# Prologue of a fused recommender tower: W1 products of the second clique first, half of the cross sums beside the first moments, table pieces read in place

**Profile.** One profiled execution on the slowest core, in us unless ns is written; L12 is line 12 of the kernel. 1 busy time (PEld: TensorE's weight loads), 2 busy tenths in 40 slices (PEclk: granted clock), 3 DMA queues, 4 the chain that ended last, 5 costly groups with the idle time before them and its releaser, 6 DMA issues.

```text
span 174.3 us, 3409 instructions
## 1 busy us (share of the span) xinstructions
PE 158.4 (91%) x1348; PEld 149.1 (86%) x1348; DVE 94.0 (54%) x310; ACT 70.8 (41%) x152; POOL 93.3 (53%) x95
## 2 busy tenths in 40 slices
PE   6955999999308999999999999999999999999995
PEld 6945998568308999998999999999999999999983
DVE  4297823989999369999998900391680000000000
ACT  2137483002400539441346930235880135692022
POOL 4778777777778777777777777777000000000000
PEclk9995699999995899999999999999999999999999
DMA  5977000100000000000000000000000000000000
GB/s 125 374 164 231 12 14 13 15 17 15 12 11 11 11 15 13 13 19 11 11 15 11 11 15 15 13 15 15 4 4 0 0 4 0 0 4 0 0 0 4
DMA packets 6364, 5.41 MB, mean 31 GB/s; under 512 B 3398, under 2 KB 5818, under 8 KB 6220
## 3 DMA queue, kind: packets, MB, share of 16 engines
q1 hardware_dynamic: 3532, 3.74, 6.9%
q0 software_dynamic: 2816, 1.45, 5.0%
HBM read 5.18 MB, written 0.00 MB: 30 GB/s over the span
## 4 chain that ended last, share of the span: by engine, by line
PE 83%; DVE 7%; DMA 6%; SPq 1%; ACT 1%; issue 1%
PE ring_ps L802 30%; PE z_ps L827 24%; DMA tab<-in_tbl_dram 6%; PE ring_ps L729 5%; PE h_ps L863 5%; PE ring_ps L766 4%; PE h_ps L875 3%; PE z_ps L742 3%; PE h_ps L858 2%; DVE coef L650 2%; DVE feat L607 2%; DVE diag L593 1%; PE ring_ps L715 1%; PE ring_ps L875 1%; PE z_ps L884 1%; DVE feat L568 1%
## 5 line engine op out<-in xcount | busy, mean ns | idle before, releaser
L333 POOL DMA_INDIRECT rows_sb<-in_tbl_dram,ids_sb x88 | 92.4, 1051 | 28.0 <-issue 26.5
L802 PE MATMUL ring_ps<-diag,feat 128*109 128x108 f32 x512 | 54.1, 267 | 7.0 <-DVE diag L593 6.6
L802 PEld LDWEIGHTS ring_ps<-diag,feat 128*109 128x109 f32 x512 | 52.7, 183 | 8.1 <-issue 8.1
L350 ACT COPY mom<-ring_ps 109x448 f32<-109x448 f32 x32 | 17.0, 532 | 27.7 <-PE ring_ps L802 27.3
L607 DVE TENSOR_TENSOR feat<-feat 128x728 f32<-128x728 f32 x32 | 28.1, 910 | 0.1
L827 PE MATMUL z_ps<-mom,coef_x 91*128 91x128 f32 x208 | 23.9, 275 | 0.0
L827 PEld LDWEIGHTS z_ps<-mom,coef_x 91*128 91x128 f32 x208 | 23.5, 192 | 0.0
L593 DVE TENSOR_TENSOR diag<-feat,mask 128x416 f32<-128x416 f32 x32 | 17.7, 585 | 0.1
L568 DVE STREAM_TRANSPOSE feat<-rows_sb 128x416 f32<-128x416 f32 (+2 forms) x12 | 7.3, 641 | 16.9 <-PE ring_ps L802 11.0
L351 ACT COPY mom<-ring_ps 64x416 f32<-64x416 f32 x32 | 15.9, 497 | 0.2
L650 DVE TENSOR_TENSOR coef<-coef,ring_ps 128x91 f32<-128x91 f32 (+6 forms) x62 | 12.4, 277 | 3.7 <-PE ring_ps L766 3.6
(11 more groups left out here) (104 smaller groups left out, 153.9 us busy)
## 6 DMA issues: line engine op xcount, KB each, us to landing
feat<-in_L_rec_W_dram SPq DMA_DIRECT2D x1, 1664.0 KB, 7.4
rows_sb<-in_tbl_dram,ids_sb POOLq DMA_INDIRECT x88, 2.3
wt<-in_W_top_dram SPq DMA_DIRECT2D x2, 512.0 KB
tab<-in_tbl_dram SPq DMA_DIRECT2D x4, 125.0 KB
w_sb<-in_L_rec_W_dram SPq DMA_DIRECT2D x1, 338.0 KB
ids_sb<-in_ids_dram SPq DMA_DIRECT2D x1, 52.0 KB, 2.1
bias_in<-in_L_rec_b_dram SPq DMA_DIRECT2D x2, 0.5 KB
dense_sb<-in_dense_ctx_dram SPq DMA_DIRECT2D x1, 32.0 KB, 6.9
```

Source lines behind the costliest of these rows:

```text
L333: nc.gpsimd.indirect_dma_start(rows_sb[:, t, f * K:(f + 1) * K], None, tables[f], bass.IndirectOffsetOnAxis(ap=ids_sb[:, t, f:f + 1], axis ...
L350: nc.scalar.copy(samples(mom_x[:, c]), src[0:ROWS, x0:x0 + C + 1])
L802: last = nc.tensor.matmul(into[0:ROWS, b, 0:COLS * QUADS], feat[:, t % 2, c, s, 0:ROWS], diag[:, t % 2, s].rearrange("p l q -> p (l q)"), ...
```

**Old kernel.**

| | before |
|---|---|
| time, median of 3 (lowest, highest) | 175.27 us (174.93, 176.26) |
| the profiled execution: time, span | 176.24 us, 174.3 us |
| mean granted TensorE clock | 0.961 |
| busy of TensorE, VectorE, ScalarE, GpSimd | 158.4, 94.0, 70.8, 93.3 us |
| first own product, first other product, first moment of tile 0, of tile 1 | 18.50, 27.66, 53.14, 81.72 us from the span's start |
| TensorE busy in 13.84 to 28.00, granted clock | 12.55 us of 14.16, 0.76 |
| TensorE busy in 44.80 to 53.10 | 1.66 us of 8.30 |
| VectorE: one `diag_of` and one `products_of` on the chain; one `choose` | 0.50, 0.83; 0.75 us |
| TensorE: one `group_rows`, one `pick_rows` | 1.30, 0.36 us |

**Reference program.**

```
# BATCH 512, 26 fields, K = 32; H1 = H2 = 128; all float32
e = stack([tbl_f[ids[:, f]] for f in range(26)], axis=1)        # 512 x 26 x 32
x1 = einsum('bik,bjk,hij->bhk', e, e, W1) + b1[None, :, None]
x2 = einsum('bik,bjk,hij->bhk', x1, e, W2) + b2[None, :, None]
z = sum(concatenate([x1, x2], axis=1), axis=-1)                 # 512 x 256
h = concatenate([z, dense_ctx], axis=1)                         # 512 x 272
h = maximum(h @ W_top1 + b_top1, 0)                             # 512 wide
h = maximum(h @ W_top2 + b_top2, 0)                             # 256 wide
y = h @ W_top3
```

**Patch.** The biases b1 and b2 are loaded ahead of the four tables. 12 warm-up matmuls become 4. The first two bf16 pieces of a table are no longer written by copies: the matmul reads the upper halves of the float32 words of `tab` and `rest`, which now lie in the diagonals' second buffer. The own products of the second clique come first, then those of the first clique in turn with the first half of the other products; the sums of the second half (banks 5 to 9) stand between tile 0's products of the second clique, and its last bank between its moments. `choose` stands between the diagonals and products of tile 0's first clique. Sums of up to three fields are one instruction. Most memsets stand ahead of the one-hot compares; all turned banks are evicted by ScalarE, those of the second table after tile 0's moments; the dense input is transposed after them.

```
         coef = sb("coef", [P, FIELDS, CW])
         stack = sb("stack", [P, C, 2, HALF])
-        coef_room = sb("coef_x", [P, 2 * C * P])
-        coef_x = coef_room[0:PAIRS, :].rearrange("r (c l h) -> r c l h", c=2, l=C)
+        coef_x = sb("coef_x", [PAIRS, 2, C, P])
...
-        piece = mom16[:, at:at + PIECES * NH * U * P].rearrange("p (x j w) -> p x j w", x=PIECES, j=NH)
-        tab = sb("tab", [P, NH, U * P])
-        rest = coef_room[:, 0:NH * U * P].rearrange("p (j w) -> p j w", j=NH)
-        chosen = stack[:, :, :, :].rearrange("p l c r -> p (l c r)")[:, 0:2 * BATCH].rearrange(
-            "p (n s) -> p n s", n=2)
+        last_piece = mom16[:, at:at + NH * U * P].rearrange("p (j w) -> p j w", j=NH)
+        room = diag[:, 1].rearrange("p b l q -> p (b l q)")
+        NT = NH * U * P
+        tab = room[:, 0:NT].rearrange("p (j w) -> p j w", j=NH)
+        rest = room[:, NT:2 * NT].rearrange("p (j w) -> p j w", j=NH)
+        chosen = room[:, 2 * NT:2 * NT + 2 * BATCH].rearrange("p (n s) -> p n s", n=2)
+
+        upper = lambda ap: ap.bitcast(BF16)[:, :, 1::2]
+        pieces = [upper(tab), upper(rest), last_piece]
         picked = sb("picked", [P, NH, TILES, BL])
...
-        WARM = 12
+        WARM = 4
...
-        own_banks = [range(f, min(f + OWN_PER_BANK, FIELDS)) for f in range(0, FIELDS, OWN_PER_BANK)]
-
...
-        other_banks = [in_turn[n:n + OTHER_PER_BANK] for n in range(0, FIELDS, OTHER_PER_BANK)]
+
+        own_banks = [range(f, min(f + OWN_PER_BANK, (c + 1) * C)) for c in (1, 0)
+                     for f in range(c * C, (c + 1) * C, OWN_PER_BANK)]
+        OWN_HALF = len(own_banks) // 2
+        other_banks = [range(c * C + a, c * C + min(a + OTHER_PER_BANK, C)) for c in range(2)
+                       for a in range(0, C, OTHER_PER_BANK)]
+        OTHER_HALF = len(other_banks) // 2
+        other_ps = [*h_ps, *h_ps, h_ps[0], h_ps[1], h_ps[0], *z_ps, h_ps[1]]
...
-        turn_ps = spare[0:FIRST] + 2 * spare + [ring[n % 4] for n in range(len(turn_banks) - LATE)]
...
+        turn_ps = [*ring[2:4], *ring] + [*h_ps, *ring[0:2]] + [*ring[2:4], *h_ps, ring[0]]
...
             with nc.allow_non_contiguous_dma(reason="a few hundred biases"):
                 sp.dma_start(w2_nat, w2).then_inc(s_w2, 16)
                 sp.dma_start(w1_sb[:, :, :], w1).then_inc(s_w1, 16)
+                sp.dma_start(bias_in[:, 0:1], b1.rearrange("(p a) -> p a", a=1)).then_inc(s_w1, 16)
+                sp.dma_start(bias_in[:, 1:2], b2.rearrange("(p a) -> p a", a=1)).then_inc(s_w1, 16)
                 for j, f in enumerate(HOT):
                     sp.dma_start(tab[0:TP, j, :], tables[f].rearrange("(p w) k -> p (w k)", p=TP)).then_inc(s_tab, 16)
-                sp.dma_start(bias_in[:, 0:1], b1.rearrange("(p a) -> p a", a=1)).then_inc(s_w1, 16)
-                sp.dma_start(bias_in[:, 1:2], b2.rearrange("(p a) -> p a", a=1)).then_inc(s_w1, 16)
                 sp.dma_start(dense_sb[:, :, :], dense_ctx.rearrange("(t p) f -> p t f", p=P)).then_inc(s_dense, 16)
...
-            act.wait_ge(s_tab, 16 * NH)
-            nc.scalar.copy(piece[0:TP, 0], tab[0:TP, :, :]).then_inc(s_piece, 1)
...
-                if n == 4:
-                    act.wait_ge(s_rest, 1)
-                    nc.scalar.copy(piece[0:TP, 1], rest[0:TP, :, :]).then_inc(s_piece, 1)
-            act.wait_ge(s_picked_pe, NH)
-            nc.scalar.copy(picked[:, :, :, :].rearrange("p j t b -> p (j t b)"), h_ps[1][:, :]).then_inc(s_picked, 1)
-            copy_turned(0, EARLY)
+            copy_turned(0, 1)
+            copy_picked(0)
+            copy_turned(1, 2)
+            copy_picked(1)
+            copy_turned(2, 4)
+            copy_picked(2)
+            copy_turned(4, EARLY)
+            copy_picked(3)
             for t in range(TILES):
                 if t == 1:
                     copy_turned(LATE, len(turn_banks))
+                    act.wait_ge(s_dense_pe, 1)
+
+                    act.wait_ge(s_gap, 1)
+                    for u in range(TILES):
+                        last = nc.scalar.copy(denseT[0:DENSE, u].rearrange("d (b q) -> d q b", q=QUADS),
+                                              dense_ps[0:DENSE, u * P:(u + 1) * P].rearrange("d (q b) -> d q b", q=QUADS))
+                    last.then_inc(s_denseT, 1)
                     act.wait_ge(s_w1s, 1)
                     act.wait_ge(s_top, 96)
                 if t >= 1:
...
                 for c in range(2):
                     copy_ones(t, c)
...
             for h in range(2):
                 dve.wait_ge(s_split, h + 1)
                 nc.vector.tensor_copy(ids_h[:, h], ids_i[:, h]).then_inc(s_pick_c, 1)
+            nc.vector.memset(cross_l[:, :, :], 0.0)
+            nc.vector.memset(bsum[:, :], 0.0)
+            nc.vector.memset(mom_l[:, :, :], 0.0)
+            nc.vector.memset(denseT[:, :, :], 1.0)
+            nc.vector.memset(feat[:, 0, :, :, PAIRS:LIN], 0.0).then_inc(s_gap, 1)
             dve.wait_ge(s_pick_c, 3)
...
-
-            dve.wait_ge(s_piece, 1)
-            nc.vector.tensor_tensor(rest[0:TP, :, :], tab[0:TP, :, :], piece[0:TP, 0],
-                                    ALU.subtract).then_inc(s_rest, 1)
             for c in range(2):
...
-            dve.wait_ge(s_w1s, 7)
+            dve.wait_ge(s_w1s, 6)
             nc.vector.tensor_copy(cross_l[:, 0:C, 0:C],
                                   cross[:, 0, WRAP:WRAP + C, :].rearrange("m i l -> m l i")).then_inc(s_w1s, 1)
-            dve.wait_ge(s_dense_pe, 1)
-            for t in range(TILES):
-
-                last = nc.vector.tensor_copy(
-                    denseT[0:DENSE, t].rearrange("d (b q) -> d q b", q=QUADS),
-                    h_ps[0][0:DENSE, t * P:(t + 1) * P].rearrange("d (q b) -> d q b", q=QUADS))
-            last.then_inc(s_denseT, 1)
-            dve.wait_ge(s_piece, 2)
-            nc.vector.tensor_tensor(piece[0:TP, 2], rest[0:TP, :, :], piece[0:TP, 1],
-                                    ALU.subtract).then_inc(s_piece, 1)
+
+            dve.wait_ge(s_tab, 16 * NH)
+            nc.vector.tensor_tensor(rest[0:TP], tab[0:TP], pieces[0][0:TP], ALU.subtract).then_inc(s_piece, 1)
+            dve.wait_ge(s_piece, 1)
+            nc.vector.tensor_tensor(pieces[2][0:TP], rest[0:TP], pieces[1][0:TP], ALU.subtract).then_inc(s_piece, 1)
 
...
                     diag_of(t, 0, g)
                     products_of(t, 0, g)
+                    if t == 0:
+                        choose(g)
                 fields_of(t, 1)
...
                 repeat_of(t, 1)
                 for g in range(CHUNKS):
                     products_of(t, 1, g)
-
-            done = 0
-            for n, fs in enumerate(other_banks):
+                    if t == 0 and g >= 1:
+                        for n in ADDS_BESIDE[g]:
+                            add_other(n)
+
+
+            ADDS_BESIDE = [[], [5, 6, 7], [8], [9]]
+            added = 0
+
+            def add_other(n):
+
+                nonlocal added
+                c, a = divmod(other_banks[n][0], C)
+                cnt = len(other_banks[n])
                 dve.wait_ge(s_other_pe, n + 1)
...
-                    done += 1
-                if n < NH:
-                    choose(n)
-
-            def copy_turned(first, end):
-
-                for n in range(first, end):
-                    group, rows, dst = turn_banks[n]
-                    if not on_act[n]:
-                        dve.wait_ge(s_ct_pe, n + 1)
-                        nc.vector.tensor_copy(dst, turn_ps[n][0:rows, 0:len(group) * P]).then_inc(s_ct_dve, 1)
+                dve.wait_ge(s_own, OWN_HALF * (1 + n // OTHER_HALF))
+                got = other_ps[n][:, 0:cnt * CROSS].rearrange("h (f u l) -> h f u l", f=cnt, u=C)
+                table = coef[:, (1 - c) * C:(2 - c) * C, c * PAIRS:(c + 1) * PAIRS].rearrange("h l r -> h r l")
+
+                def at(r, f_cnt, d_step, d_cnt):
+                    one = table[:, r, :]
+                    return bass.AP(one.tensor, one.offset, [list(one.ap[0]), [1, f_cnt], [d_step, d_cnt], list(one.ap[1])])
+
+
+                parts = [(at(a, cnt, C, ND), got[:, :, WRAP:, :])]
+                if a >= WRAP:
+                    parts.append((at(C - 1 + a, cnt, C - 1, WRAP), got[:, :, 0:WRAP, :][:, :, ::-1, :]))
+                else:
+                    for k in range(cnt):
+                        down = min(WRAP, a + k)
+                        if down:
+                            parts.append((at(C - 1 + a + k, 1, C - 1, down),
+                                          got[:, k:k + 1, WRAP - down:WRAP, :][:, :, ::-1, :]))
+                        if down < WRAP:
+                            parts.append((at((C - 1) * (down + 1) + C + a + k, 1, C - 1, WRAP - down),
+                                          got[:, k:k + 1, 0:WRAP - down, :][:, :, ::-1, :]))
+                for k, (dst, src) in enumerate(parts):
+                    if k <= 1 and added:
+                        dve.wait_ge(s_add, added)
```

(168 more changed lines are left out.)

5 lines of the change are left out of this document (removed).

**Estimate beforehand.** TensorE was taken to bound the kernel, busy in 158.4 of 174.3 us, with gaps in the prologue. Terms: 175.3 - 4 - 8 - 2 + 1.5 = 162.8 us, range 159.8 to 166.8.

**Effect.** Change in run time: -6.1%.

| | before | after |
|---|---|---|
| time, median (lowest, highest) | 175.1 us of 4 runs (174.38, 176.26) | 164.48 us of 4 runs (163.79, 165.65) |
| the profiled execution: time, span | 176.24, 174.3 us | 165.65, 163.5 us |
| mean granted TensorE clock | 0.961 | 0.979 |
| first own product | 18.50 us | 12.82 us |
| first moment of tile 0 | 53.14 us | 39.50 us |

The ratio is 0.9394, 95% interval 0.9319 to 0.947: 10.6 us faster. The profiled execution of the kernel after is the slowest of its four: the three others have spans of 162.0 to 162.8 us and mean granted clocks of 0.989 to 0.990.

A forecast was written before the change was run, and what follows sets the result against it.

The forecast's parts named there:

- The first own product at 14.5 us, 4 us gained: Prologue: no table-piece copy, biases ahead of the tables and 8 fewer warm-up matmuls start own products at about 14.5, not 18.50 us.
- the low clock of that stretch only to move: TensorE's low clock in the stretch from 13.84 us was expected to move earlier, not to go; no size given.
- The stretch from there to tile 0's moments 26.5 instead of 34.6 us, 8 us gained: First own product to tile 0's moments: half the sums behind the features and picking beside them fill TensorE's 6.6 us standstill.
- the forecast's 25 us of work: TensorE's work from first own product to moments: own 9.1, other 7.1, groups 5.2, turned 2.5, folds 1.4 us.
- 2 us from the low clock behind the standstill: Tile 0's first 64 moment records take 8.80 us where the next 64 take 6.29; 2 us of that return.
- 1.5 us given back, by waits for the sums in the second clique's moments, the evictions and the dense transposes: About 1.5 us lost to sum waits within the second clique's moments, the second table's eviction after them, and dense transposes.
- The gathers of the last tile end some us before it begins: At the last tile, its gathers were said to end some us before its start; no exact size given.

**Why the prediction was nearly right, and where it was not.**

The prediction was 162.8 us, range 159.8 to 166.8; measured were 164.48. That the total came within 1.7 us is in part luck: 2.2 us more were gained than forecast, and 3.9 us more given back. The main cause of the 10.6 us is that tile 0's moments begin at 39.50 instead of 53.14 us, 13.6 us earlier. With only the second half of the cross products and sums put back ahead of the features, these moments began at 47.76 us and the kernel took 169.75 us, 5.3 more. With the biases landing late again and 12 warm-up matmuls they began at 45.33 us and it took 166.5 us, about 2.0 more by the medians, with intervals that overlap. The two costs don't add up to the gain: in both profiled executions tile 1's later start had no low clock behind it, which gave 3.2 us back.

**The first own product at 14.5 us, 4 us gained: under-sized.** It started at 12.82 us, 5.7 earlier. The biases were there when the one-hot compares ended at 10.71 us, so nothing waited for them. With them late again and 12 warm-up matmuls, the own products waited 2.14 us, until 16.99 us; the 1.5 us from there to the 18.50 of before go with the rest of the change (no copy of the table piece, the dense transposes moved behind), which wasn't tried alone. In the kernel before the biases weren't yet what held the own products: VectorE was done with them at 15.80 us, and TensorE transposed until 18.50. I had also expected the low clock of that stretch only to move; it went (0.76 from 13.84 to 28 us before, 1.00 from 13 to 27 us after). Ten transposes of W2 took 2.40 us at it before, 14 took 1.88 us after, about 1 us of the missing 1.7 as an estimate from these rows.

**The stretch from there to tile 0's moments 26.5 instead of 34.6 us, 8 us gained: right.** It took 26.68 us, 7.96 less. TensorE is busy for 24.98 us of it, as the forecast's 25 us of work had it; its longest idle time is 1.70 us.

**2 us from the low clock behind the standstill: right, a little small.** The 128 records of tile 0 took 12.59 instead of 15.09 us, 2.5 less.

**1.5 us given back, by waits for the sums in the second clique's moments, the evictions and the dense transposes: the step that failed.** 5.4 us were given back in the profiled execution. TensorE waited for no sum there. Where the time went was the start of tile 1, which the prediction did not look at. The contraction of tile 0 ends near 65.9 us, but tile 1 starts at 67.75 us: TensorE waits 1.87 us there, where it had waited only 0.41 us before. With the small items (dense transposes 0.43 us, a last bank 0.31) 2.2 us are lost by its start, and the low clock behind it (mean granted clock 0.57 from 67.75 to 75.60 us) makes the period to tile 2 31.4 instead of 28.2 us, 3.2 lost. The sum closes: 5.7 + 8.0 + 2.5 - 2.2 - 3.2 = 10.8 us, the difference of the spans (174.3 - 163.5).

**"The gathers of the last tile end some us before it begins": wrong as a reassurance.** Before, the last row was used at 123.38 us and tile 3 began at 138.0 us, 14.6 us of slack. With the change that row came no earlier (124.70 us), but TensorE did: tile 3 begins at 127.2 us, and of the 2.5 us left VectorE needs about 1.8. With the fold's additions left out and no low clock behind tile 1, tiles 2 and 3 began at 97.08 and 126.49 us behind standstills of 1.02 and 1.06 us, and the time was 165.36 us, no gain. With three unread gathers more the kernel took 167.45 us, 3.0 more. So the low clock at tile 1 hides a second limit about 0.7 us beneath it (127.2 against 126.5 us). From tile 3's start to the end TensorE needs 36.3 us, so that limit puts the span at 162.8 us, an estimate from these rows. The three other executions of the changed kernel have spans of 162.0 to 162.8 us: they fit a kernel that the gathers hold at tiles 2 and 3, but no trace of them shows it.

**What holds tile 1.** The chain names the gathers, whose last row lands at 65.85 us, but VectorE itself was free only at 65.74 us, because the fold's 84 additions (7.33 us) stand ahead of tile 1's features. Leaving out tile 1's last 9 gathers moved the start by 0.35 us (162.3 us in all), leaving out the fold's additions by 0.03 us (165.36 us), both by 1.58 us, to 66.17 us with no idle time (160.35 us).

**What stays open.** Why a low clock followed the 1.87 us standstill at tile 1 in the changed kernel and not the ones of 1.65, 1.18, 1.65 and 1.64 us in four of the variants. Each is one profiled execution, and the one with the low clock is also the longest, so its length may be the reason as well as chance. The three other executions of the changed kernel had higher mean clocks, 0.989 to 0.990 against 0.979, and were 0.7 to 1.5 us shorter, so they lost less to a low clock; where it stood in them isn't recorded. The Trainium skill, in TensorE: Matmul & The Clock Gate, Part 1, says of a kernel's start that how many matmuls run at the lower clock differs between runs of the same kernel. These traces agree: the 26 transposes of W2 took 3.80 us in the changed kernel and 4.82 and 5.04 us in two variants with the same code up to there, behind standstills of 1.26, 2.17 and 1.90 us. Nor was the removal of the table-piece copies tried alone.

**What to carry to other kernels.**

When a change moves one engine's work forward by many us, list the streams that it doesn't move (here 88 gathers, 29.6 us a tile against 28.1 us of TensorE) and compare their arrival with every later tile's new start, not only the last one, and with the consumer's work in between. A chain of waits names one releaser; look at what the waiting engine was doing until then, since a second limit may end 0.1 us earlier, and a cut of the named one then moves the start by 0.35 us, as here, and not by 1.58. And once a slow clock or a wait stands above such a stream's floor, removing it returns only the distance to the floor.

**What the runs showed of the hardware.**

Behind a standstill of TensorE of 2.14 us, ahead of the own products, their first 30 records took 6.60 instead of 4.89 us, and behind one of 3.61 us the next 16 moment records took 3.12 us instead of 1.75, the time of 16 such records at the high clock of 2.4 GHz. In all, the low clock behind the standstill of 1.87 us at tile 1 cost 3.2 us, that behind 2.14 us 1.7 us, and that behind 3.61 us 1.4 us (the period to the next tile was 29.55 instead of 28.12 us).

A gather of 128 rows of 128 bytes landed 2.4 us (median) after its issue, but the stream is paced by GpSimd, 0.94 us for most of them and 0.30 us between two. The Trainium skill, in DMA: Bandwidth & Descriptors, Anatomy of one DMA, fits a GpSimd-issued DMA as about 2.0 us plus its bytes over a rate; the 2.4 us of the trace lie 0.4 us above that fixed part.

Reading the upper halves of float32 words in place as bf16 weights cost TensorE nothing that shows: half a group, three matmuls of which two read upper halves, took 0.65 us (24.92 to 25.57 us), and a whole group of six 1.30 us, as before with packed pieces.
